# Attention with split fp32 operands: each head's v as low and high part side by side in one stationary, with the softmax sums added on GpSimd

## What was changed

Each head's v lies in one tile as low part, high part and two columns of ones. With `eh` as the moving operand one matmul over [low | high] gives both products on different partitions of one bank (A, one half of the accumulator); `el` goes with [high | ones] into the other half (B). The column sums of `eh` no longer come with the matmul: for three tiles of four GpSimd adds the exponentials into one tile, ScalarE and GpSimd split that sum into high and low part, and two matmuls with ones bring it into B; the fourth tile's sum goes into B by two direct matmuls. A and B belong to one unit (4 tiles, 512 queries) at a time: ScalarE copies A out, ScalarE takes the sums out of B, VectorE adds B to A's copy, and GpSimd adds the other half of A. Scaling by the inverse and the split of the head's output run on 128 partitions, with transfers to place the parts. The maxima are the same; they start 7 tiles ahead instead of 9. The last head's pieces are reordered to fit. The core of the diff:

```diff
-MAX_AHEAD = 9
+MAX_AHEAD = 7
...
+VB = 2 * D + 4
+VT = HEADS * VB + D
...
+def summed_tiles(h, n):
+    return QT - 2 if (h, n) == (LAST, 1) else QT - 1
...
+        def head_high_v(h, j):
+            return v_all[:, v_start(j, h) : v_start(j, h) + P]
+        def head_low_v(h, j):
+            start = v_start(j, h) + D
+            return v_all[:, start : start + (P if h == LAST else D + 2)]
+        def ones_after(h):
+            return block[:, 0 : P if h == LAST else D + 2]
...
+                def added(ins):
+                    ins.then_inc(e_added, 1)
+                    steps[0] += 1
+                    pool.wait_ge(e_added, b * ADD_STEPS + steps[0])
+                def add_tile(h, j):
+                    pool.wait_ge(e_hi, b * TILES + h * ST + j + 1)
+                    e = eh[j % 2]
+                    if j % QT == 0:
+                        pool.wait_ge(add_lo, (b * HEADS + h) * NH + j // QT)
+                        added(nc.gpsimd.tensor_tensor(e_add[:], e[:, half(0)].bitcast(F32), e[:, half(1)].bitcast(F32), ALU.add))
+                    else:
+                        for a in range(2):
+                            added(nc.gpsimd.tensor_tensor(e_add[:], e_add[:], e[:, half(a)].bitcast(F32), ALU.add))
+                def low_sum(h, n):
+                    unit = (b * HEADS + h) * NH + n
+                    pool.wait_ge(add_hi, unit + 1)
+                    pool.wait_ge(b_filled, unit)
+                    nc.gpsimd.tensor_tensor(e_low[:], e_add[:], e_high[:].bitcast(F32), ALU.subtract).then_inc(add_lo, 1)
+                    pool.wait_ge(add_lo, unit + 1)
+                def add_rest(h, n):
+                    pool.wait_ge(b_added, b * UNITS + NH * h + n + 1)
+                    r = slice(D, P) if n or h == LAST else slice(0, D)
+                    c = half(1 if h == LAST else h % 2)
+                    nc.gpsimd.tensor_tensor(hf[r, c], hf[r, c], ha[r, half(n)], ALU.add).then_inc(h_added, 1)
+                    pool.wait_ge(h_added, b * UNITS + NH * h + n + 1)
+                def scale_head(h):
+                    pool.wait_ge(rden_back, 16 * NH * (b * LAST + h + 1))
+                    pool.wait_ge(h_added, b * UNITS + NH * (h + 1))
+                    c = half(h % 2)
+                    nc.gpsimd.tensor_tensor(hf[:, c], hf[:, c], inverse[:], ALU.mult).then_inc(h_scaled, 1)
                     pool.wait_ge(h_scaled, b * LAST + h + 1)
-                    pool.wait_ge(h_hi, b * LAST + h + 1)
-                    nc.gpsimd.tensor_tensor(low, hf[r, :], high.bitcast(F32), ALU.subtract).then_inc(h_lo, 1)
-                    pool.wait_ge(h_lo, 1 + b * LAST + h + 1)
+                def low_head(h):
+                    done = b * LAST + h
+                    pool.wait_ge(h_hi, done + 1)
+                    if done:
+                        pool.wait_ge(h_in, 16 * 2 * NH * done)
+                    nc.gpsimd.tensor_tensor(
+                        head_low[:], hf[:, half(h % 2)], head_high[:].bitcast(F32), ALU.subtract
+                    ).then_inc(h_lo, 1)
+                    pool.wait_ge(h_lo, done + 1)
+                for h in range(HEADS):
+                    if h:
+                        low_sum(h - 1, 1)
+                    add_tile(h, 0)
+                    if h > 1:
+                        low_head(h - 2)
+                    add_tile(h, 1)
+                    if h:
+                        add_rest(h - 1, 1)
+                    add_tile(h, 2)
+                    low_sum(h, 0)
+                    add_tile(h, QT)
+                    add_tile(h, QT + 1)
+                    add_rest(h, 0)
+                    if h < LAST:
+                        add_tile(h, QT + 2)
+                    if h:
+                        scale_head(h - 1)
+                low_sum(LAST, 1)
+                low_head(LAST - 1)
+                assert steps[0] == ADD_STEPS, steps
...
             def exp_high(b, i, src, width, scale):
                 act.wait_ge(hi_done, 1 + b * TILES + max(i - 1, 0))
+                if i > 1:
+                    act.wait_ge(e_added, b * ADD_STEPS + steps_before(i - 1))
                 nc.scalar.activation(eh[i % 2][:, 0:width], src, ACT.Exp, scale=scale).then_inc(e_hi, 1)
...
-                def copy_head(h):
-                    act.wait_ge(pv_done, 1 + b * TILES + (h + 1) * ST)
-                    act.wait_ge(h_lo, 1 + b * LAST + h)
-                    nc.scalar.activation(hf[:], bank["acc"][:], ACT.Copy).then_inc(drained["acc"], 1)
+                def high_sum(h, n):
+                    unit = (b * HEADS + h) * NH + n
+                    act.wait_ge(e_added, b * ADD_STEPS + steps_before(h * ST + (n + 1) * QT))
+                    act.wait_ge(b_filled, unit)
+                    nc.scalar.activation(e_high[:], e_add[:], ACT.Copy).then_inc(add_hi, 1)
+                def copy_a(h, n):
+                    act.wait_ge(hi_done, 1 + b * TILES + h * ST + (n + 1) * QT)
+                    act.wait_ge(h_added, max(b * UNITS + NH * (h - 1) + n + 1, 0))
+                    nc.scalar.activation(ha[:, half(n)], bank["acc"][:, half(0)], ACT.Copy).then_inc(a_taken, 1)
+                def copy_denominators(h, n):
+                    act.wait_ge(b_filled, (b * HEADS + h) * NH + n + 1)
+                    ps = bank["acc"][:, half(1)]
+                    if h == LAST:
+                        act.wait_ge(h_lo, b * LAST + LAST - 1)
+                        nc.scalar.activation(hf[0:D, half(1)], ps[D:P, :], ACT.Copy).then_inc(b_taken, 1)
+                    else:
+                        nc.scalar.activation(den_row(h)[:, half(n)], ps[D : D + 1, :], ACT.Copy).then_inc(b_taken, 1)
                 def head_hi(h):
-                    act.wait_ge(h_scaled, b * LAST + h + 1)
-                    r = rows_of(h)
-                    nc.scalar.activation(hh[set_of(h // 2)][r, :], hf[r, :], ACT.Copy).then_inc(h_hi, 1)
+                    done = b * LAST + h
+                    act.wait_ge(h_scaled, done + 1)
+                    if done:
+                        act.wait_ge(h_in, 16 * 2 * NH * done)
+                    nc.scalar.activation(head_high[:], hf[:, half(h % 2)], ACT.Copy).then_inc(h_hi, 1)
...
+                        if j == QT - 1 or (j == ST - 1 and h < LAST):
+                            copy_a(h, j // QT)
+                        if j == QT - 1:
+                            high_sum(h, 0)
+                        if j == (ST - 2 if h == LAST else ST - 1):
+                            high_sum(h, 1)
                         if split:
                             split_qk(b, *split)
                         if i + 1 < HEADS * ST:
                             head_exp_full(i + 1)
-                        if h < LAST and j == ST - 1:
-                            copy_head(h)
-                        if h == LAST and j >= 5:
-                            tail_hi_piece(j - 5)
+                        if h > 1 and j == 0:
+                            head_hi(h - 2)
+                        if h and j == 0:
+                            copy_denominators(h - 1, 1)
+                        if j == QT:
+                            copy_denominators(h, 0)
...
+                def add_b(h, n):
+                    dve.wait_ge(b_filled, (b * HEADS + h) * NH + n + 1)
+                    dve.wait_ge(a_taken, b * UNITS + NH * h + n + 1)
+                    if h > 1:
+                        dve.wait_ge(h_lo, b * LAST + h - 1)
+                    if h == LAST:
+                        dst, part = hf[D:P, half(1)], slice(0, D)
+                    else:
+                        dst, part = hf[n * D : (n + 1) * D, half(h % 2)], slice(0, D) if n else slice(D, P)
+                    nc.vector.tensor_tensor(dst, bank["acc"][0:D, half(1)], ha[part, half(n)], ALU.add).then_inc(b_added, 1)
...
+                        if h and j == 1:
+                            add_b(h - 1, 1)
+                        if j == QT + 1:
+                            add_b(h, 0)
...
+                a_bank, b_bank = (bank["acc"][:, half(i)] for i in range(2))
+                def head_sums(h, j):
+                    i = h * ST + j
+                    pe.wait_ge(e_hi, b * TILES + i + 1)
+                    for a in range(2):
+                        w = ones_after(h)
+                        nc.tensor.matmul(b_bank[0 : w.shape[1], :], w, eh[i % 2][:, half(a)], start=False, stop=False)
                 def head_pv_hi(h, j, a):
                     i = h * ST + j
+                    n, t = divmod(j, QT)
                     if a == 0:
-                        if j == 0:
-                            wait_free(b, ("pv", h))
+                        if i == 0:
+                            wait_free(b, ("pv",))
+                        if t == 0:
+                            pe.wait_ge(a_taken, b * UNITS + NH * h + n)
                         pe.wait_ge(e_hi, b * TILES + i + 1)
-                    key, n = key_tiles(j)[a]
-                    moving = eh[i % 2][:, half(a)]
```

(121 more changed lines are left out.)

302 lines of the change are left out of this document (160 added, 142 removed).

## The program it belongs to

```python
xn = group_norm(x, norm_w, norm_b)                        # layer 0
qkv = einsum('bchw,oc->bohw', xn, qkv_w)
q, k, v = split(qkv.reshape(B * 8, 3 * 64, N), 3, axis=1)
attn = softmax(einsum('bct,bcs->bts', q * scale, k * scale), axis=-1)
h = einsum('bts,bcs->bct', attn, v)
x = einsum('bchw,oc->bohw', h, proj_w) + proj_b + x
q = Wq @ x + bq; k = Wq @ x + bq                          # layer 1
attention = softmax(einsum('bnd,bdm->bnm', q, k), axis=-1)
x = gamma * einsum('bcj,bij->bci', Wv @ x + bv, attention) + x
```

## The kernel as it stood

| what | value |
|---|---|
| time, median of 3 runs | 2938.38 us (2938.35 to 2939.49) |
| the profiled execution | 2937.39 us, span 2935.4 us |
| PE busy | 2865.1 us (98%), 12160 matmuls |
| DVE busy | 2115.3 us (72%) |
| ACT busy | 1572.2 us (54%) |
| POOL busy | 417.8 us (14%) |
| PE on the chain that ended last | 91% |

### Its profile

One profiled execution on the slowest core, in us unless ns is written; L12 is line 12 of the kernel. 1 busy time (PEld: TensorE's weight loads), 2 busy tenths in 40 slices (PEclk: granted clock), 3 DMA queues, 4 the chain that ended last, 5 costly groups with the idle time before them and its releaser, 6 DMA issues.

```text
span 2935.4 us, 33246 instructions
## 1 busy us (share of the span) xinstructions
PE 2865.1 (98%) x12160; PEld 2340.4 (80%) x12160; DVE 2115.3 (72%) x2934; ACT 1572.2 (54%) x1915; POOL 417.8 (14%) x253
## 2 busy tenths in 40 slices
PE   4999999999999999999999999999999999999997
PEld 3888888888888888888888878888888888888876
DVE  4777767777677777777767777677776777767775
ACT  2566436664366643666436664366643665446653
POOL 2011010110101201111011110111110111101111
PEclk9999999999999999999999999999999999999999
DMA  8321222222233122321123221332213322133110
GB/s 310 91 76 44 101 72 83 76 62 72 72 85 78 58 72 77 96 67 53 72 78 103 66 70 50 90 99 67 80 40 83 97 66 80 44 87 105 48 40 29
DMA packets 119009, 230.35 MB, mean 78 GB/s; under 512 B 48704, under 2 KB 48960, under 8 KB 115392
## 3 DMA queue, kind: packets, MB, share of 16 engines
q1 hardware_dynamic: 118848, 228.23, 25.9%
HBM read 131.47 MB, written 28.02 MB: 54 GB/s over the span
## 4 chain that ended last, share of the span: by engine, by line
PE 91%; DVE 3%; DMA 3%; ACT 2%; issue 1%; POOL 1%; SPq 0%; POOLq 0%; DVEq 0%; ACTq 0%
PE ps_s L1199 9%; PE ps_s L1200 9%; PE ps_misc L1193 8%; PE ps_acc L1249 8%; PE ps_acc L1250 8%; PE ps_acc L1260 8%; PE ps_misc L1141 6%; PE ps_misc L1143 6%; PE ps_misc L1142 6%; PE ps_s L1142 4%; PE ps_s L1143 4%; PE ps_s L1141 4%; PE ps_misc L1405 2%; PE ps_acc L1405 2%; PE ps_misc L1395 2%; PE ps_misc L1396 2%
## 5 line engine op out<-in xcount | busy, mean ns | idle before, releaser
L653 ACT ACTIVATE eh<-ps_s 128x1024 fp32r<-128x1024 f32 (+1 forms) x640 | 602.2, 941 | 741.6 <-PE ps_s L1200 740.6
L884 DVE TENSOR_REDUCE mx_half<-ps_misc 128x1 f32<-128x512 f32 x976 | 664.3, 685 | 351.4 <-PE ps_misc L1193 340.5
L930 DVE TENSOR_TENSOR el<-ps_s,eh 128x1024 fp32r<-128x1024 f32 (+1 forms) x640 | 710.5, 1110 | 82.1 <-ACT ps_s L656 55.8
L656 ACT ACTIVATE ps_s<-ps_s 128x1024 f32<-128x1024 f32 (+1 forms) x640 | 599.6, 937 | 0.0
L1249 PE MATMUL ps_acc<-eh,vh 128*128 128x512 f32 x1024 | 404.4, 395 | 1.6 <-ACT hf L691 1.6
L1250 PE MATMUL ps_acc<-eh,vl 128*128 128x512 f32 x1024 | 403.9, 394 | 0.0
L1199 PE MATMUL ps_s<-q_hh,k_hl 128*128 128x512 f32 x896 | 356.5, 398 | 3.4 <-DVE el L930 2.5
L1200 PE MATMUL ps_s<-q_lm,k_h 65*128 65x512 f32 x896 | 355.1, 396 | 0.0
L1260 PE MATMUL ps_acc<-el,vh 128*128 128x512 f32 x1024 | 308.8, 392 | 0.0
L1193 PE MATMUL ps_misc<-k_hl,q_hh 128*128 128x512 f32 x720 | 297.8, 423 | 5.1 <-DVE mx_half L884 5.0
L1193 PEld LDWEIGHTS ps_misc<-k_hl,q_hh 128*128 128x128 f32 x720 | 219.3, 309 | 57.3 <-DVE mx_half L884 29.9
(11 more groups left out here) (156 smaller groups left out, 4382.9 us busy)
## 6 DMA issues: line engine op xcount, KB each, us to landing
w_qk<-qk_hl SPq DMA_DIRECT2D x70, 512.0 KB, 3.4
w_v<-v_hl SPq DMA_DIRECT2D x22, 1024.0 KB, 6.6
x_in<-in_x SPq DMA_DIRECT2D x8, 2048.0 KB, 8.1
x_mid<-in_x SPq DMA_DIRECT2D x8, 2048.0 KB, 8.4
out<-x_mid SPq DMA_DIRECT2D x16, 1024.0 KB, 4.5
k_hl<-q_hh SPq DMA_DIRECT2D x96, 128.0 KB, 2.2
k_hl<-q_lm SPq DMA_DIRECT2D x96, 128.0 KB, 2.2
q_hh<-q_hh SPq DMA_DIRECT2D x96, 128.0 KB, 2.2
```

The source lines that it names most:

```text
L653: nc.scalar.activation(eh[i % 2][:, 0:width], src, ACT.Exp, scale=scale).then_inc(e_hi, 1)
L884: drain(nc.vector.reduce_max(mx_half[h % 2][:, t, n : n + 1], misc(pair), AX_X), what)
L930: nc.vector.tensor_tensor(el[i % 2][:, 0:width], src, eh[i % 2][:, 0:width].bitcast(F32), ALU.subtract).then_inc(emptied, 1)
```

## Forecast, written ahead of the run

The prediction took TensorE to set the pace in the head loop. From 2938 us it took 114 for saved matmuls and added 45 for waits at unit boundaries: 2869 us, between 2826 and 2935.

## On the chip

Change in run time: +5.4%.

The change made the kernel slower: 3095.75 us median (3093.32 to 3098.74, 4 runs) against 2938.36 us, a ratio of 1.0538 (95% interval 1.0523 to 1.0552), 157 us more.

The account below looks back on a forecast made before the run.

Parts of the forecast that it names:

- The matmuls saved: TensorE, whole kernel: 62 fewer matmuls per image, 496 in eight images, at 0.23 us each 114 us less.
- The loss at a unit's boundary: TensorE waits for VectorE's addition from B ahead of a maximum: 0.35 us at each of 128 units, about 45 us.
- all engines fit on average: Head loop, per head: TensorE 25.9 us, VectorE about 22.4, ScalarE about 21, GpSimd about 20 plus waits.
- The strongest way to a slower end: Head loop: GpSimd's 16 operations at 1.7 us need 27 us a head, 29 with interlocks, about 3020 us; slower 0.19.
- the estimate of 1.2: GpSimd in a head: about 16 operations on 512 columns at 1.2 us each, half of a 2.4 us row.
- the average loads that the prediction gave three helpers: Per head of 25.9 us: VectorE about 22.4 us, ScalarE about 21, GpSimd about 20 plus waits.

Follow-up runs that it names:

- the last run: Changed kernel with q, k unit put back ahead, VectorE's addition and GpSimd's later additions on 16 columns, last head's 2 MB loads behind small transfers: 2918.37 us.

## Afterwards

### Why the prediction was wrong

**The main cause.** The change took 116 us of matmuls away and put 279 us of new waits of TensorE (time beyond 0.2335 us a matmul) in their place: 21.8 us an image in heads 0 to 6, 13.1 us in the last head and the projection behind it. They come from dependent short operations of VectorE, ScalarE and GpSimd at the boundary of each unit of four tiles, and from the transfers that the last head now needs. The largest piece that one edit gave back is the order of a few matmuls: with the q, k unit (three matmuls that finish half of a later head's q or k) put back ahead of the products with v, and nothing left out, the kernel took 3029.93 us, 66 us less. Taken away one after another, the pieces were worth:

| taken away, each on top of the ones above it | time, us | less by |
|---|---|---|
| nothing (the change) | 3095.75 | |
| the q, k unit put back ahead of the products with v | 3029.93 | 66 |
| VectorE's addition from B on 16 of 512 columns | 3002.57 | 27 |
| GpSimd's later additions on 16 of 512 columns | 2978.95 | 24 |
| 2 MB of weight loads in the last head issued behind the small transfers | 2918.37 | 61 |

The second and third cut leave out parts of the result, so the last time is not that of a usable kernel; it shows where 177 of the 279 us lay. In another order the pieces have other sizes: the loads alone gave 21 us, GpSimd's additions alone nothing (3106.93 us). What remains, about 100 us, was not taken apart. In the trace it lies in the heads 0 to 6 (10.4 us of loss an image against 3.5 before, by the wait rows mostly waits for VectorE) and in the last head and the projection behind it (6.2 against 0.1). Of these, 4.6 us an image, 37 us in all, lie behind the last head's tiles, about as much in every run with the change: 1.8 us is a wait for the transfer of head 6, 1.5 us stands ahead of the next layer's first matmul.

The maxima that start 7 tiles ahead instead of 9 were not tested alone. In the changed kernel's trace the scores waited only once for the transfer that returns the maxima, 4.3 us in all, which speaks against a large share for it.

**The matmuls saved: right.** The prediction counted 496 fewer matmuls at 0.23 us, 114 us. The profile shows 11664 instead of 12160, and 0.2335 us each makes 116 us.

**The loss at a unit's boundary: the step that failed.** The prediction said that all engines fit on average, and put 0.35 us a unit, 45 us in all, for VectorE's addition from B ahead of a maximum; it gave no working for the 0.35 us. Heads 0 to 6 alone lose 1.56 us a unit more than before (21.8 us over 14 units), 174 us in all. That TensorE's maximum waits for VectorE was named rightly, and the addition's own part was of the size forecast or less: cut to 16 of 512 columns, with the q, k unit back in place, it gave 27 us. What was left out is when VectorE's work can begin. The diff moved the q, k unit behind the products with v in the first tile of a unit, about 1.2 us later, and its low part stands in VectorE's order ahead of the addition and of the maximum that TensorE needs. Putting the unit back was worth 66 us. The prediction did not mention this move. GpSimd's additions, which the prediction held to fit, were worth another 24 us once VectorE's chain was shorter.

**The last head: missing.** The prediction priced all units alike. From its second tile on the last head has no q, k unit and no maxima to fill TensorE's time, so its second and third tile have 8 matmuls each, 1.9 us, while GpSimd's two additions for it take 2.6 us. And the heads' outputs now pass through transfers; in the last head these stood in the queue behind 2 MB of weights, and the projection of head 5 waited for them. The last head and the projection behind it lost 13.2 us an image where they had lost 0.1, 105 us in all: alone nearly the whole gain of 116 us.

**The strongest way to a slower end: the right side, the wrong mechanism.** It let GpSimd's operations take 1.7 us, which made 27 us a head, 29 with the waits behind it, and about 3020 us in all. They took 1.29 us, near the estimate of 1.2, and cutting its later additions alone to 0.22 us saved nothing (3106.93 us). GpSimd matters only as a second limit: with VectorE's chain shortened the same cut gave 24 us.

**VectorE's order.** That the addition does harm because it stands ahead of the maximum was also tested. Behind it, the kernel took 3091.58 us, and with the q, k unit back in place the later position was even 12 us worse. With the addition moved alone, VectorE worked without a gap there, so the wait only went to the next maximum.

### What to carry to other kernels

When an engine that sets the pace loses work, the new pace has to be read from the tightest stretch, between the operations that hand over a bank, with the order of each engine's queue and the time at which its first input is there; the average loads that the prediction gave three helpers, 77 to 86% of a head's time, said nothing of it. Price the stretches that lack the filler work (the last head, the tail) on their own. And a cut that gains nothing alone may be hidden behind another limit: GpSimd's additions gave nothing at first and 24 us once the longer chain was gone, and the reordered loads 21 us alone and 61 us behind it.

### What the runs showed of the hardware

- VectorE and GpSimd did not slow each other down here. GpSimd's busy time went from 417.8 to 1420.7 us, and VectorE's subtraction that makes the low exponentials stayed at 1216 and 1217 ns. It reads PSUM and one tile of SBUF. The Trainium skill, "SBUF — State Buffer", section "Who interferes with whom", says that a VectorE instruction with at most one SBUF input outside the two-port modes does not contend with GpSimd. The trace agrees.
- A transfer of 128 KB took 2.3 us from issue to landing in the median, but in the last head about 8 us (issued by 678.7, used at 686.8) behind 2 MB of loads from the same queue. The Trainium skill, "DMA: Bandwidth & Descriptors", section "Queues, rings and completion order", says that each DMA engine takes the descriptors of a ring in order. The trace agrees, and with the loads issued behind the small transfers TensorE's wait for them was gone.
- In the last head a wait cost TensorE more than its own length. After three waits of 1.45, 0.51 and 1.36 us in the last head matmuls started 0.43 us apart instead of 0.23, the 1.2 GHz level instead of 2.4, for some nine matmuls, and the granted clock of that stretch was 0.81. With only the third of them gone the clock still fell to a mean of 0.83 over 10 us in that image; in the last run, where the first and the third are gone and the second is shorter, it was 1.00 throughout that head.
- GpSimd took 1.28 us for 64x512 and 1.29 us for 128x512 elements, and 0.22 us for 128x16: here the columns set the time, not the partitions.
